# Moving the down-projection, one weight rounding and the rounding of x in a six-layer transformer kernel

## The edit

TensorE issues the down-projection of pair g - 3 ahead of the last of the eight matmuls of the output product, where it stood behind it; VectorE adds the down-projection ahead of the attention's residual. ScalarE, no longer GpSimd, rounds x for the layer norm's mean (`f_nh`), between the shift of x and the copy of O. At a change of layer, ScalarE rounds V's weights ahead of the copies of Q, K and P of the slot's second half, where it did so behind them; GpSimd makes the second rotary table at the head of the slot and splits V's weights ahead of the gated product.

```diff
--- before.py
+++ after.py
@@ -514,11 +514,9 @@
                 pool.tensor_tensor(f_lo[:, :], f_y, f_hi[:, :].bitcast(F32), ALU.subtract).then_inc(s["f_split"], 1)
 
             def part_x(f):
-                pool.wait_ge(s["f_shifted"], CREDIT + 2 * f + 2)
+                pool.wait_ge(s["f_x_rounded"], CREDIT + f + 1)
                 pool.wait_ge(s["f_mean"], CREDIT + f)
                 pool.sem_inc(s["pool_waited"], 1)
-                pool.tensor_copy(f_nh[:, :], f_x).then_inc(s["f_x_rounded"], 1)
-                pool.wait_ge(s["f_x_rounded"], CREDIT + f + 1)
                 pool.tensor_tensor(f_nl[:, :], f_x, f_nh[:, :].bitcast(F32), ALU.subtract)\
                     .then_inc(s["f_x_parted"], 1)
 
@@ -546,6 +544,8 @@
             def slot(g, norm=True, ff=True, ahead=True, more=True, after=None, layer=None):
 
                 f = g - 2
+                if after == 7:
+                    table(layer, 1)
                 scale(g, 1)
                 if norm:
                     part_x(f)
@@ -553,13 +553,12 @@
                     rotate(g + 1, 0, 0)
                     low(g + 1, 1)
                     rotate(g + 1, 0, 1)
+                    if after == 7:
+                        split_weights(layer, 2)
                     if ff:
                         part_gated(g - LAG)
                     if after == 3:
                         split_down(layer)
-                    if after == 7:
-                        table(layer, 1)
-                        split_weights(layer, 2)
                     scale(g + 1, 0)
                     if after == 6:
                         table(layer, 0)
@@ -1107,11 +1106,11 @@
                     if norm:
                         pe.wait_ge(s["f_log"], CREDIT + g - 1)
                     v(g + 1, 0)
-                    if att:
-                        project_out(g - 1, first=7)
                     if ff:
                         q_read(2 * g + 3)
                         down_parted(g - LAG)
+                    if att:
+                        project_out(g - 1, first=7)
 
             pe.wait_ge(s["zeroed"], 16)
             pe.wait_ge(s["bf_ready"], 3)
@@ -1320,6 +1319,11 @@
                 act.activation(x[0:64], of_sequence(h1, f)[0:64], ACT.Copy).then_inc(s["f_shifted"], 1)
                 act.activation(x[64:128], of_sequence(h1, f, 1)[64:128], ACT.Copy).then_inc(s["f_shifted"], 1)
 
+            def round_x(f):
+                act.wait_ge(s["f_shifted"], CREDIT + 2 * f + 2)
+                act.wait_ge(s["f_mean"], CREDIT + f)
+                act.activation(f_nh[:, :], f_x, ACT.Copy).then_inc(s["f_x_rounded"], 1)
+
             def square(f, of=EACH_F):
                 act.wait_ge(s["f_centred"], CREDIT + f + 1)
                 if of is EACH_F:
@@ -1375,6 +1379,8 @@
                 inverse_norms(g, 1)
                 if shifted:
                     shift(g - 2)
+                if norm:
+                    round_x(g - 2)
                 if att:
                     copy_o(g - 1, 0)
                 exps(g, 0, 0)
@@ -1391,14 +1397,14 @@
                 if ahead:
                     high(g + 1, 1)
                     square_of(g + 1, 0, 1)
+                if after == 7:
+                    round_weights(layer, 2)
                 copy_q(g, 1)
                 copy_k(g, 1)
                 copy_p(g, 0)
                 if ff:
                     act.preload_act_table_set("natural_log_exp_and_others")
 
-                if after == 7:
-                    round_weights(layer, 2)
                 if norm:
                     square(g - 2)
                 if att:
@@ -1757,10 +1763,10 @@
                 if ahead:
                     rope_products(g + 1, 1, 0)
                     rope_products(g + 1, 1, 1)
+                    if ff:
+                        add(g - LAG)
                     if att:
                         residual(g - 1)
-                    if ff:
-                        add(g - LAG)
                     norms(g + 1, 1)
 
             def final(b):
```

## The program it belongs to

```python
for i in range(DEPTH):                      # DEPTH = 6
    x = attn_layer(shift_tokens(x), Wqkv[i], q_scale[i], k_scale[i], Wo[i]) + x
    x = ffn_layer(shift_tokens(x), ln_g[i], ln_b[i], W1[i], b1[i], W2[i], b2[i]) + x

def attn_layer(x, Wqkv, qs, ksc, Wo):       # local windows of 32, each sees itself and the one before
    q, k, v = split(x @ Wqkv)
    q, k = rotary(l2norm(q) * qs), rotary(l2norm(k) * ksc)
    return local_attention(q, k, v) @ Wo

def ffn_layer(x, g, bln, W1, b1, W2, b2):
    a, gate = split((layernorm(x) * g + bln) @ W1 + b1)
    return a * gelu(gate) @ W2 + b2
```

## Baseline

| what | us |
|---|---|
| time before, median of 3 (lowest to highest) | 1641.06 (1640.53 to 1642.22) |
| the profiled execution, its own time | 1645.05 |
| its span in the profile | 1643.3 |
| TensorE busy, of the span | 1550.8 (94%) |
| VectorE, ScalarE, GpSimd busy | 1306.4, 1281.8, 1251.5 (80%, 78%, 76%) |
| TensorE on the chain that ended last | 85% |
| mean granted TensorE clock | 0.98 |
| one 128x256 rounding on ScalarE (L1340, mean of 48) | 0.417 |
| one 128x256 rounding on GpSimd (L520, mean of 46) | 0.398 |
| one rotary table on GpSimd (L482, mean of 12) | 0.743 |

### Its profile

The page is one execution under the profiler, slowest core; times in us unless marked ns, Lnnn a source line. Parts: engine busy times, 40 slices in busy tenths (PEclk is TensorE's granted clock), DMA queues, the critical chain, the costliest instruction groups (busy, mean ns, idle before and its releaser), DMA issues.

```text
span 1643.3 us, 90342 instructions
## 1 busy us (share of the span) xinstructions
PE 1550.8 (94%) x37082; PEld 1277.6 (78%) x37082; DVE 1306.4 (80%) x1945; ACT 1281.8 (78%) x2012; POOL 1251.5 (76%) x1000
## 2 busy tenths in 40 slices
PE   7898699999999999999999999999999999999987
PEld 3575478888888887888888888888888878888865
DVE  5576768888888887888888888888888888888853
ACT  5696558788887887888888888788787888887863
POOL 2203758889888889889889888889888899888841
PEclk9899799999999999999999999999999999999988
DMA  3000233233324322334223342332343223322221
GB/s 128 2 0 1 51 74 97 68 71 73 86 61 118 72 64 61 91 80 113 53 71 72 89 107 67 74 72 55 90 117 75 68 54 77 89 68 66 66 60 44
DMA packets 75873, 116.75 MB, mean 71 GB/s; under 512 B 17310, under 2 KB 27292, under 8 KB 74908
## 3 DMA queue, kind: packets, MB, share of 16 engines
q1 hardware_dynamic: 75804, 115.99, 28.3%
HBM read 19.04 MB, written 1.05 MB: 12 GB/s over the span
## 4 chain that ended last, share of the span: by engine, by line
PE 85%; issue 6%; POOL 4%; DVE 2%; ACT 1%; DVEq 0%; DMA 0%; POOLq 0%; SPq 0%; ACTq 0%
PE ps L703 14%; PE ps L969 9%; PE ps L944 9%; PE ps L895 9%; PE ps L820 8%; PE ps L823 7%; PE ps L824 7%; PE ps L888 3%; PE ps L991 2%; PE ps L692 2%; PE ps L993 2%; PE ps L992 2%; POOL arena L467 1%; POOL arena L476 1%; DVE h L1729 1%
## 5 line engine op out<-in xcount | busy, mean ns | idle before, releaser
L467 POOL TENSOR_TENSOR arena<-arena 128x1024 f32<-128x1024 f32 x192 | 457.1, 2381 | 33.3 <-DVE arena L1661 19.7
L476 POOL TENSOR_TENSOR arena<-arena,rnorm 128x1024 f32<-128x1024 f32 x192 | 361.6, 1904 | 91.7 <-ACT rnorm L1266 91.7
L703 PE MATMUL ps<-cst,arena 64*128 64x64 f32 x6656 | 290.4, 230 | 28.2 <-issue 8.8
L703 PEld LDWEIGHTS ps<-cst,arena 64*128 64x128 f32 x6656 | 248.5, 140 | 77.6 <-issue 58.4
L1255 ACT ACTIVATE arena<-ps 128x1024 f32<-128x1024 f32 x192 | 197.1, 1027 | 104.4 <-DVE arena L1661 103.2
L1657 DVE TENSOR_TENSOR arena<-ps,rope 128x1024 f32<-128x1024 f32 x192 | 233.8, 1218 | 29.8 <-PE ps L824 27.0
L1661 DVE TENSOR_TENSOR arena<-ps,rope 128x1024 f32<-128x1024 f32 x192 | 233.2, 1215 | 0.0
L823 PE MATMUL ps<-wqkv_lo,x_hi 128*128 128x512 f32 x576 | 228.9, 397 | 0.0
L824 PE MATMUL ps<-wqkv_hi,x_hi 128*128 128x512 f32 x576 | 228.7, 397 | 0.0
L1671 DVE TENSOR_REDUCE norm<-arena 128x16 f32<-128x1024 f32 x192 | 224.5, 1209 | 0.3 <-ACT arena L1255 0.2
L820 PE MATMUL ps<-wqkv_hi,x_lo 128*128 128x512 f32 x576 | 200.7, 430 | 0.6 <-issue 0.6
(11 more groups left out here) (162 smaller groups left out, 2994.6 us busy)
## 6 DMA issues: line engine op xcount, KB each, us to landing
v_sb<-v_nat SPq DMA_DIRECT2D x576, 130.0 KB
v_sb<-v_nat SPq DMA_DIRECT2D x192, 65.0 KB
wqkv_sb<-wqkv SPq DMA_DIRECT2D x6, 1536.0 KB, 6.4
v_sb<-v_sb SPq DMA_DIRECT2D x96, 65.0 KB
wo_sb<-wo SPq DMA_DIRECT2D x6, 512.0 KB, 3.8
w_sb<-w SPq DMA_DIRECT2D x6, 341.0 KB, 4.1
x<-xT SPq DMA_DIRECT2D x1, 1024.0 KB, 5.0
scl<-scales SPq DMA_DIRECT2D x6, 128.0 KB, 6.1
```

The lines of the kernel that those rows point to most:

```text
L467: pool.tensor_tensor(t_cos[:, m, j, :], t_cos[:, m, j, :], t_sin[:, j, :], ALU.add)\
L476: pool.tensor_tensor(x, x, rnorm[:, H * j:H * j + H].unsqueeze(2).to_broadcast([P, H, D]), ALU.mult).then_inc(s[done], 1)
L703: mm = pe.transpose(ps[0:width, bank + t, 64 * c:64 * c + 64], src[r], ident[r, r], tile_position=(64 * t, 0))
```

## Measured

About level: a run takes 0.4% less time than it did.

The changed kernel takes 1638.11 us (median of 20 runs, 1631.06 to 1644.43), the kernel before 1642.81 us (median of 20). The ratio is 0.996 with a 95% interval of 0.9947 to 0.9974: faster by 0.4%, some 6.6 us (4.3 to 8.7); the two medians are 4.7 us apart. The prediction had said no change.

What follows compares the result with a forecast made beforehand. The prediction took TensorE, busy for 94% of the span, to set the time. Its terms, -5.4 + 5 + 1.5, gave about +1 us: no change, 1642 us, from 1632 to 1651.

Steps and rivals of the forecast that it cites:

- The place and the mechanism of this gain: Slot's head: TensorE's attend waits 0.23 us for VectorE's add of the down-projection; the moved output matmul runs inside that wait.
- what the product was worth: Slot's head: one output matmul leaves the way, add and attend come 0.12 us earlier, 5.4 us less over about 45 slots.
- the rounding on ScalarE: Slot's middle: rounding x, 0.42 us, exceeds ScalarE's idle time before the copy of O; every other slot loses 0.21 to 0.25 us.
- The change of layer: TensorE's wait for GpSimd's rest of x: table (0.74 us) enters, rounding (0.40 us) leaves; 0.3 us worse, five times, 1.5 us.

## Afterwards

### Why the prediction was wrong

**What happened.** The kernel got 0.4% faster (ratio 0.996, 0.9947 to 0.9974), and the cause is the pair of new orders at the slot's end. In the kernel before, TensorE stood in front of the attend (the next slot's first product of the attention with V) until VectorE had added the down-projection, 0.23 us in the slot read and 9.2 us in 39 places. With the output's last product moved behind the down-projection, and the addition ahead of the residual, the addition comes earlier, the product fills the time, and the wait is gone. With these two orders alone a middle slot (the time from one addition of the down-projection to the next, away from a change of layer) took 29.32 us, against 29.53 before and 29.34 in the whole change. With TensorE's order alone it took 29.87 us, because the addition then waited for the product through the residual; with the product put ahead of V's projection instead, 29.58 us. VectorE's order alone was not tried; in the kernel before VectorE was done with the residual and stood idle for 0.63 us until TensorE's down-projection ended, so that its order alone should not bring the addition forward (argued, not shown).

**The place and the mechanism of this gain were right.** The prediction named this wait, and said that the product would run inside it.

**The step that failed first: what the product was worth.** The prediction took the output product for one matmul of 0.12 us, the distance of two neighbouring matmuls of the down-projection, and so let the addition move by 0.12 us a slot, -5.4 us in all (45 slots; the stretch measured has 38 middle ones and five at a change of layer). Those neighbours are matmuls on rounded parts. The output product is a full float32 one, and shows two records for each product. The timeline of the changed kernel, seven such products and what follows them, down to V's last matmul:

```profile
825.85 3.19 PE L968 MATMUL ps<-arena,wo_sb 128*128 128x256 f32 x14
828.69 0.58 PE L819 MATMUL ps<-wqkv_hi,x_lo 128*128 128x512 f32 x1
...
830.03 0.39 PE L823 MATMUL ps<-wqkv_hi,x_hi 128*128 128x512 f32 x1
```

V's last matmul in the kernel before:

```profile
827.93 0.40 PE L824 MATMUL ps<-wqkv_hi,x_hi 128*128 128x512 f32 x1
```

Seven products take 828.69 - 825.85 = 2.84 us, 0.41 us each, more than three times the term in the sum. The Trainium skill's "FP8 and Floating Point Precision", section "TensorE Precision Notes", says that true float32 takes four passes through the array; four times the 0.12 us of a rounded pass is an estimate of 0.48 us, and the trace's 0.41 us lies a little under it. Against V's projection the addition moved by 0.44 us: from 2.14 us behind the start of its last matmul (827.93 to 830.07) to 1.70 us (830.03 to 831.73). That is more than the wait, so the whole 0.23 us went. From V's last matmul to the attend it is 2.52 us (830.03 to 832.55) where it was 2.77 (827.93 to 830.70); some 0.06 us came back at a later wait (below), and the slot fell by 0.215 us: x 38 = -8.2 us in the middle slots. It could not give more. With a second product moved behind as well, and the rest as with the two orders alone, the slot stayed at 29.31 us, for the time in front of the attend was now full of work.

**The second step that failed: the rounding on ScalarE.** Later in the slot TensorE's values product waits for a square that ScalarE makes behind its copy of O, two exponentials, a table load and the gate. The prediction took a delay of the copy of O to reach that square in full. It charged 0.21 to 0.25 us to every other slot, 5 us in all, for what the rounding of x exceeds ScalarE's idle time in front of the copy. Done alone, the rounding left a middle slot at 29.52 us, and that wait at 15.2 us in all against 15.1: no cost. The copy of O did come 0.17 us late in the slots with the shorter idle time, but the table load behind it came 2.99 us after the start of the transpose of O, against 2.98 before. The row closed up behind the rounding: the exponentials started 0.92 us after a copy's start in the changed kernel (838.38 to 839.30), though that copy lasts 1.02 us, and 1.05 us after it in the kernel before (807.04 to 808.09). The Trainium skill's "ScalarE: Activation LUTs", section "What ACT_TABLE_LOAD costs", has it that activations back to back overlap by about 93 ns; the trace agrees, with 1.02 - 0.92 = 0.10 us here. In the kernel before the same two did not overlap, and why is not shown. That ScalarE had been idle ahead of the copy is not enough for it, since the copy of P of the kernel before overlaps what follows it by 0.10 us behind 0.68 us of idle time:

```profile
804.41 1.02 ACT L1303 ACTIVATE arena<-ps 128x1024 f32<-128x1024 f32 x1 [0.68 <-PE ps L703]
805.33 0.22 ACT L1262 ACTIVATE norml<-normg 128x32 f32<-128x32 f32 x1
```

The values' wait, which the prediction expected to grow by the rounding, grew from 0.34 to 0.40 us in the changed kernel. But it grew as much with the two orders alone, where ScalarE rounds nothing: over 44 places it sums to 15.1 us before, 17.7 in the changed kernel and 17.8 with the orders alone. So it belongs to the orders. Behind the later residual VectorE's centring (the scores less their largest), which the exponential waits for, ends later: 2.36 us after the start of the transpose of O (837.63 to 839.99) where it was 2.14 before (806.28 to 808.42). In the changed kernel the second exponential ends, and the table load starts, 0.68 us after the centring (839.99 to 840.67), of which 0.62 us are the exponential itself, where it was 0.84 us before.

**The change of layer: the sign was right, its parts were not all seen.** The prediction gave 0.3 us more for each of five slots, 1.5 us, for the rotary table that GpSimd now makes ahead of the rest of x, less the rounding that left it. The five gave 1.7 us, of which about 0.8 us are one slot at a lower granted clock (0.95, where its neighbours of that kind had 1.00), so that the agreement of the sum is in part luck; by the medians a slot grew by 0.21 us. Two effects stand behind it. Taking the rounding from GpSimd, for which TensorE waits there, gains 0.42 us a slot: done alone, 31.05 fell to 30.63 us. Making the table ahead of the rest of x costs more: with the moves at a change of layer undone, the slot of the changed kernel fell from 31.26 to 30.59 us, and the mean's wait from 1.60 to 0.87 us, which is the table's 0.75 us. TensorE's matmuls show no wait for V's weights in the kernel before, so having them early gave nothing. These moves cost the change 0.67 us a slot, about 3.4 us in the five.

**The sum.** Predicted -5.4 + 5 + 1.5, about +1 us; measured in the slots -8.2 + 0 + 1.7, -6.4 us before rounding. The first term was two thirds of what it should have been, and the second, the larger miss, was not there.

### What to carry to other kernels

Cost a matmul by its own kind: take the distance to the next start over a run of the same product, not over its neighbours. Counting records is not enough either, for two records at the neighbours' 0.12 us would be 0.24 us, and the product took 0.41. Here a wait at the end of a chain was turned into time only when the chain got shorter and other work was put into the wait; moving the product the other way shortened the chain and gained nothing, and moving it without VectorE's order made the slot 0.34 us longer. Ahead of charging an instruction to an engine on the path, follow the row two or three instructions on: a delay of 0.17 us was given back before anyone waited for it.

### What the runs showed of the hardware

An idle stretch on the weight-load row need not be a stall of TensorE: in front of the transpose of Q it showed 0.33 us, while the passes of a float32 product ran; a second product put there lengthened the stretch from the first product to the transpose from 0.53 to 0.96 us and gained nothing.

The same pair of ScalarE instructions can follow each other at different distances: the first exponential started 1.05 us after the copy of O in the kernel before, and 0.92 us after it with a rounding in front of the copy. What decides it stays open.
